# The third batch's scoring moved behind the attention, and the last experts' jobs of two batch pairs interleaved

## The chip, the cores and the metric

The kernel runs on one core of a Trainium2 chip. The metric is the device time of one execution in microseconds, as the median of several runs. An execution was also profiled; all rows below are of that one.

## The reference

Inputs are `x` (4 x 1024 x 256, float32) and a context (4 x 77 x 192). Four residual layers follow each other: cross attention with 8 heads, a feed-forward layer with two of eight experts per batch, cross attention with 16 heads, and the layer that the change touches, in which each expert chooses its tokens:

```
logits = einsum('bsd,de->bse', x, Wg) + bg          # 16 experts, x is layer-normalised
pv = transpose(softmax(logits, axis=-2), (0, 2, 1))  # softmax over the 1024 tokens
vals, idx = top_k(pv, 64)                            # each expert takes 64 tokens of a batch
h = relu(tok @ w1 + b1); h = relu(h @ w2 + b2); h = h @ w3 + b3   # 256 x 256 each, tok = x[b, idx]
outputs = zeros.at[b, idx].add(h * vals)
```

The result is the residual stream plus these outputs.

## The kernel before, in words

Everything up to the second attention is left as it is. The core's engines (TensorE for matmuls and turns, VectorE, ScalarE, GpSimd, and SyncE for the DMA queue) each run a list of instructions in written order; semaphores join them.

**The second attention** (`attention_phase`, name `a1`) is a loop of steps (line 979 for TensorE, 1081 ScalarE, 1207 VectorE, 1311 GpSimd). A unit is 128 tokens by 8 heads; there are 64 units, 16 for each batch, and a step `s` scores unit `s` while later parts of earlier units run: turning the probabilities at lag 2, the product with the values at lag 3 (`attend`), the residual at lag 4, statistics at lags 6 to 9. GpSimd normalises the probabilities (line 1278), and splits them into a high and a low half (line 1284).

**The choice** (`Choice`) is threaded through these steps. For a finished batch ScalarE normalises the rows (line 439), SyncE sends them to DRAM for the later gathers, TensorE turns them in four pairs of tiles (`turn_pair`, line 456), ScalarE copies the pairs, TensorE scores them in two halves (`logits`, line 476), and VectorE takes the scores (`take`, lines 487, 489). Two batches make a pair `q`: batches 0 and 1 are pair 0, batches 2 and 3 pair 1. Once both batches of a pair are scored, eight rounds on VectorE (`round`, lines 501 to 507) find 8 values each; rows and values are widened (`widen_rows`, line 536; `widen_values`, line 530), TensorE turns the wide tile (`turn_wide`, line 545), VectorE merges both halves of the tokens (`choose`, lines 552 to 565; line 560 makes the row numbers that a gather needs), ScalarE takes exponentials, and `weigh` (lines 576 to 582) makes the gate weights. In this kernel batches 0, 1 and 2 are scored in the attention's steps, and all of pair 0's choice up to `choose` ends in step 65, where GpSimd also issues the first four gathers (`fetch_first`). Batch 3 is normalised by VectorE and scored among the first expert jobs; pair 1's choice follows there.

**The experts** (`experts_phase`). A job `k` is a pair and an expert: 128 tokens (64 of each of two batches). GpSimd gathers them (`fetch`, line 1805), TensorE turns them (`turn`, line 1895), two layers with relu (lines 1909, 1958) and a last one (line 1919) follow in steps, VectorE scales the result into an output slot (line 1988), and GpSimd adds it to the output in DRAM by an accumulating scatter (`add_out`, line 2018). An add waits until the previous add **of the same pair** has landed (`ex.added[q]`), as two experts may have chosen the same token. A job's turn needs its gather, and a gather needs a free slot of ten. GpSimd does gathers and adds in the order of two lists: `ADDS` and `FETCHES`.

The jobs' order is: pair 0's experts 0 to 11, then experts 12 to 15 for both pairs in turn, then pair 1's experts 11 down to 0. So jobs 20 to 31 are all of pair 1, and the first of pair 1 is job 13. The adds of pair 1 begin as the tenth of the list (`ADDS`: 0 to 7, 13, 8, 15, 9, ...).

Of the kernel before, what the change touches and what calls it, by code (L numbers as in the profile page):

```python
# [22 lines left out]
P = 128  # L23
# [20 lines left out]
ROUNDS1, JOBS1, SLOTS1, FETCHED1 = K1 // 8, 2 * E1, 8, 10  # L44
# [14 lines left out]
class Program:  # L59


    def __init__(self, nc, ctx):
# [24 lines left out]
        with ExitStack() as over:  # L87
            self.xg = self.sb("f1.xg", [P, FETCHED1, D], F32, over)
            self.acts = self.sb("f1.acts", [P, 3, 2, KD * P], F32, over)
# [495 lines left out]
def attention_phase(pr, block, name, heads, kT, vT, bo_in, load=None, front=None, after=None, choice_constants=None,  # L585
                    choice=None, fetch_first=None):
# [25 lines left out]
    CHOICE_ROUNDS = (51, 53, 55, 57, 59, 61, 63, 64) if choice else ()  # L612
    SUMS_AT, LAST_ROUND_AT, MERGE_AT = (54, 64, 65) if choice else (-1,) * 3
# [14 lines left out]
    with ExitStack() as ctx:  # L628
# [253 lines left out]
        def _(pe):  # L882
# [96 lines left out]
            for s in range(STEPS):  # L979
# [33 lines left out]
                if s == MERGE_AT:  # L1013
                    pe.wait_ge(choice.xT_copied, 4 * (B - 2) + 3)
                    choice.turn_wide(pe, 0, pr.bank[MISC[1]])

        @block.scalar
        def _(act):
# [62 lines left out]
            for s in range(max(UNITS + LAG_T, len(uses))):  # L1081
# [22 lines left out]
                if s < UNITS:  # L1104
                    exp(s)
                if t in NORMALISED_AT:
# [4 lines left out]
                if s == LAST_ROUND_AT:  # L1111
                    choice.widen_values(act, 0)
# [11 lines left out]
        def _(dve):  # L1124
# [82 lines left out]
            for s in range(STEPS):  # L1207
# [26 lines left out]
                b, t = choosing(s)  # L1234
                if t == 1:
                    choice.shift(dve, b, rstd_done)
                if t in (5, NT + 1):
# [3 lines left out]
                if s == LAST_ROUND_AT:  # L1241
                    choice.widen_rows(dve, 0)
                if s == MERGE_AT:
                    choice.choose(dve, 0, pr.bank[MISC[1]])
# [26 lines left out]
        def _(pool):  # L1271
# [39 lines left out]
            for s in range(STEPS):  # L1311
# [4 lines left out]
                if s == MERGE_AT:  # L1316
                    fetch_first(pool)
# [442 lines left out]
class Experts:  # L1760


    OUT, EARLY, ALONE = 8, 4, 12
    JOBS = [(0, e) for e in range(ALONE)] + [(q, e) for e in range(ALONE, E1) for q in range(2)] + [(1, e) for e in reversed(range(ALONE))]
# [44 lines left out]
    def fetch_first(self, pool):  # L1809
        for k in range(self.EARLY):  # L1810
            self.fetch(pool, k)


def experts_phase(pr, block, att, choice, ex, y_out, w1_in, w2_in, w3_in):
# [295 lines left out]
```

## Time and profile before

| what | value |
|---|---|
| median of 3 runs | 1074.16 us (1073.64 to 1076.38) |
| the profiled execution | 1075.77 us |
| its span | 1074.0 us |
| busy in the span: TensorE, VectorE, ScalarE, GpSimd | 992.5, 707.0, 508.0, 508.6 us |
| mean TensorE clock granted | 0.965 of full |

The span is the time from the first to the last instruction that the profiler recorded. The second attention's steps run from about 600 to 928 us, the expert jobs from there to 1033 us, and the last adds to the end. In the timeline's rows the columns are: start in us, duration in us, engine, line of the kernel, operation, written tile <- read tiles, shape, count, and in brackets the idle time ahead with what ended it.

### The profile page before, as it was taken

The numbers are of one execution on the slowest core, as the hardware profiler recorded it, in microseconds if no ns is written. First come the engines' busy times: TensorE is split into PE (matmuls) and PEld (weight loads), VectorE is DVE, ScalarE is ACT, GpSimd is POOL, SyncE is SP. The second block draws the span as 40 slices with busy tenths as digits, with TensorE's granted clock in tenths as the row PEclk, the third lists the DMA queues.
The fourth block names the chain that finished last, engine by engine and source line by source line (L and its number), as shares of the span: only waits on it lengthen the run. The fifth ranks groups of instructions, "written<-read, shape, count | busy, mean of one in ns | idle before, by whom it ended". The sixth has DMA issues, their size and how long they took to land.

```text
span 1074.0 us, 19917 instructions
## 1 busy us (share of the span) xinstructions
PE 992.5 (92%) x7304; PEld 897.8 (84%) x7304; DVE 707.0 (66%) x1561; ACT 508.0 (47%) x1104; POOL 508.6 (47%) x559
## 2 busy tenths in 40 slices
PE   8799999799999999999999799999999999699940
PEld 5699989687899999999999699998998999599940
DVE  3688978894768566676744677876876889682210
ACT  4666657542434333243322555667657656254410
POOL 1477858595020010011000376775775776637852
PEclk9999999899999999999999799999999999899975
DMA  9000002200220120202200010100200206484532
GB/s 309 2 2 2 2 1 79 79 2 1 79 79 9 71 80 0 78 0 79 79 8 1 1 60 1 41 2 2 79 2 2 79 2 204 149 255 84 112 47 24
DMA packets 49943, 58.73 MB, mean 55 GB/s; under 512 B 5048, under 2 KB 46144, under 8 KB 49856
## 3 DMA queue, kind: packets, MB, share of 16 engines
q1 hardware_dynamic: 43712, 49.17, 13.6%
q0 software_dynamic: 6144, 8.39, 4.5%
q8 instruction: 55, 0.90, 0.3%
q14 instruction: 32, 0.26, 0.1%
HBM read 44.97 MB, written 12.58 MB: 54 GB/s over the span
## 4 chain that ended last, share of the span: by engine, by line
PE 64%; DVE 6%; POOL 4%; DMA 2%; issue 2%; ACT 1%; POOLq 0%; DVEq 0%
PE banks L1505 15%; PE banks L1488 15%; PE banks L929 9%; PE banks L951 9%; PE banks L1909 4%; DMA out<-f1.yo,f1.rows 2%; PE banks L941 2%; PE banks L1919 2%; PE banks L764 2%; POOL f0.acc L1737 1%; PE banks L772 1%; POOL f0.scaled L1734 1%; DVE f1.idx L505 1%; PE banks L939 1%; PE banks L456 1%
## 5 line engine op out<-in xcount | busy, mean ns | idle before, releaser
L1582 ACT ACTIVATE f0.hid<-banks,f0.b 128x512 f32<-128x512 f32 x128 | 87.9, 687 | 239.4 <-PE banks L1488 231.0
L1505 PE MATMUL banks<-f0.w_hi,f0.h_hi 128*128 128x256 f32 x512 | 146.8, 287 | 1.6 <-DVE f0.h_lo L1636 1.6
L1505 PE MATMUL banks<-f0.w_lo,f0.h_hi 128*128 128x256 f32 x512 | 143.7, 281 | 0.0
L1505 PE MATMUL banks<-f0.w_hi,f0.h_lo 128*128 128x256 f32 x512 | 143.7, 281 | 0.0
L1634 DVE CAST f0.h_hi<-f0.hid 128x512 fp32r<-128x512 f32 x128 | 59.1, 462 | 116.8 <-ACT f0.hid L1582 116.5
L1284 POOL TENSOR_TENSOR a1.pT_lo<-a1.pT,a1.pT_hi 128x640 fp32r<-128x640 f32 x64 | 100.6, 1572 | 70.6 <-ACT a1.pT L1048 70.6
L929 PE MATMUL banks<-g_hi,xT_hi 128*128 128x308 f32 x384 | 124.7, 325 | 1.1 <-DVE xT_lo L1129 1.0
L167 POOL TENSOR_TENSOR wait_carry<-one 128x1 f32<-128x1 f32 x35 | 7.9, 225 | 246.2 <-DVE f0.xn L1617 133.0
L929 PE MATMUL banks<-g_hi,xT_lo 128*128 128x308 f32 x384 | 118.7, 309 | 0.0
L929 PE MATMUL banks<-g_lo,xT_hi 128*128 128x308 f32 x384 | 118.5, 309 | 0.0
L1278 POOL TENSOR_TENSOR a1.en<-a1.ex,a1.rc 128x512 f32<-128x512 f32 (+1 forms) x128 | 88.5, 713 | 39.6 <-DVE a1.rc L1157 37.2
L1505 PEld LDWEIGHTS banks<-f0.w_hi,f0.h_hi 128*128 128x128 f32 x512 | 96.6, 189 | 7.2 <-DVE f0.h_lo L1636 2.1
L1488 PE MATMUL banks<-xT_hi,f0.w_hi 128*128 128x512 f32 x256 | 101.8, 398 | 0.0
L1488 PE MATMUL banks<-xT_lo,f0.w_hi 128*128 128x512 f32 x256 | 101.6, 397 | 0.0
L951 PE MATMUL banks<-v_hi,a1.pT_hi 128*128 128x256 f32 x320 | 95.0, 297 | 6.7 <-DVE x_res L1165 6.7
L1505 PEld LDWEIGHTS banks<-f0.w_hi,f0.h_lo 128*128 128x128 f32 x512 | 97.9, 191 | 3.5
L1488 PE MATMUL banks<-xT_hi,f0.w_lo 128*128 128x512 f32 x256 | 100.0, 391 | 0.0
L1505 PEld LDWEIGHTS banks<-f0.w_lo,f0.h_hi 128*128 128x128 f32 x512 | 96.5, 188 | 0.0
L1636 DVE TENSOR_TENSOR f0.h_lo<-f0.hid,f0.h_hi 128x512 fp32r<-128x512 f32 x128 | 93.2, 728 | 4.4
L951 PE MATMUL banks<-v_lo,a1.pT_hi 128*128 128x256 f32 x320 | 89.7, 280 | 0.0
L951 PE MATMUL banks<-v_hi,a1.pT_lo 128*128 128x256 f32 x320 | 89.6, 280 | 0.0
L929 PEld LDWEIGHTS banks<-g_hi,xT_hi 128*128 128x128 f32 x384 | 74.2, 193 | 2.4 <-DVE xT_lo L1129 1.7
(240 smaller groups left out, 2726.7 us busy)
## 6 DMA issues: line engine op xcount, KB each, us to landing
stage<-f_w SPq DMA_DIRECT2D x16, 1024.0 KB, 6.9
f1.w<-f_w SPq DMA_DIRECT2D x30, 256.0 KB, 4.4
x_res<-x_in SPq DMA_DIRECT2D x4, 1024.0 KB, 12.3
out<-x_res SPq DMA_DIRECT2D x4, 1024.0 KB, 4.9
xn_rows<-f1.xn SPq DMA_DIRECT2D x4, 1024.0 KB, 4.9
f1.w_kv<-f_w SPq DMA_DIRECT2D x9, 256.0 KB, 6.3
f1.w_x<-f_w SPq DMA_DIRECT2D x6, 256.0 KB, 8.3
f1.w_last<-f_w SPq DMA_DIRECT2D x6, 256.0 KB, 6.2
```

The costliest lines, as they stand in the source:

```text
L764: mm = pe.matmul(pr.bank[banks[odd]][:, bass.ts(r, NC)], wqT[rows, g * GP + r, bass.ts(j, P)], kT[rows, g * GP + r, bass.ts(b, NC)], start ...
L929: mm = pe.matmul(score_bank[u % 2][:, half, :], xt[:, kd, bass.ts(t, P)], gm[p][:, kd, bass.ts(half, HALF)], start=(i == 0), stop=(i == 3 ...
L941: mm = pe.transpose(probT_bank[:, bass.ts(c, P)], now[:, bass.ts(c, P)], pr.ident[:])
L951: mm = pe.matmul(av_bank[:, 0:D], pt[:, u % 2, bass.ts(c, P)], vm[p][:, c, :], start=(i == 0), stop=(i == 3 * NCH - 1))
L1278: ins = pool.tensor_tensor(part.rearrange("p (h j) -> p h j", j=width)[:, :, 0:hi - lo], e3[:, :, lo:hi], rc[:, u % 2, :].unsqueeze(2).to_ ...
L1284: pool.tensor_tensor(pT_lo[:, u % 2, :], pT[:, u % 2, :], pT_hi[:, u % 2, :].bitcast(F32), ALU.subtract).then_inc(pT_lo_done, 1)
L1488: mm = pe.matmul(h_bank[i % 2][:], w1_of(wt, j, kd, f), xt[:, kd, bass.ts(c, CHK)], start=(n == 0), stop=(n == 3 * KD - 1))
L1505: mm = pe.matmul(y_of(i, t), ht[:, i % RING, bass.ts(t, P)], w2_of(wt, j, f), start=(f == 0 and n == 0 and t % 2 == 0), stop=(f == FT - 1 ...
L1582: act.activation(hid[:, i % 2, :], h_bank[i % 2][:], ACT.Gelu, bias=b1[:, j, f:f + 1]).then_inc(gelu_done, 1)
L1634: dve.tensor_copy(h_hi[:, i % RING, :], hid[:, i % 2, :]).then_inc(h_hi_done, 1)
L1636: dve.tensor_tensor(h_lo[:, i % RING, :], hid[:, i % 2, :], h_hi[:, i % RING, :].bitcast(F32), ALU.subtract).then_inc(h_lo_done, 1)
L1909: mm = pe.matmul(h_bank[n][:, bass.ts(m, P)], weights(k, n, kd, m * P, m * P + P), act_in(n, k)[:, bass.ts(kd, P)], start=(kd == 0), stop= ...
```

## The change

The change edits what happens from step 50 of the second attention on:

- `choosing` gets an end: TensorE's turns and scorings, ScalarE's copies and VectorE's takes run in the attention's steps for batches 0 and 1 only. Batch 2 is still normalised there (`choosing(s, B - 1)`), but turned, scored and taken behind the attention, before batch 3, which now also is scored before the first job and not among the jobs (`turn_and_score`).
- Of pair 0's eight rounds seven stay in the attention, at steps 50, 52, 55, 57, 59, 61 and 63. The eighth, the widening, the wide turn and the merging come behind it, and with them the first gather; `fetch_first` is gone.
- VectorE's order behind the attention is: eighth round, widening, batch 2's two takes, normalising batch 3, merging pair 0, batch 3's two takes, weighing pair 0, four rounds of pair 1, and then the jobs' scalings with the other rounds between them.
- The jobs' order is nine of pair 0, then groups of two of pair 1 for one of pair 0. The wide tile of pair 1 is turned in step 8 instead of 9, ahead of the turn of job 9, the first of pair 1.
- Twelve slots for gathered rows instead of ten, six output slots for each pair instead of eight. GpSimd's order is written as `AHEAD` and `TURNS`, groups of adds and then gathers; `fetch` and `add_out` are as before.

```diff
-ROUNDS1, JOBS1, SLOTS1, FETCHED1 = K1 // 8, 2 * E1, 8, 10
+ROUNDS1, JOBS1, SLOTS1, FETCHED1 = K1 // 8, 2 * E1, 8, 12
...
-    def choosing(s):
+    def choosing(s, end=B // 2):
...
-        return (b, t) if choice and 0 <= b < B - 1 else (None, None)
+        return (b, t) if choice and 0 <= b < end else (None, None)
...
-    CHOICE_ROUNDS = (51, 53, 55, 57, 59, 61, 63, 64) if choice else ()
-    SUMS_AT, LAST_ROUND_AT, MERGE_AT = (54, 64, 65) if choice else (-1,) * 3
+    CHOICE_ROUNDS = (50, 52, 55, 57, 59, 61, 63) if choice else ()
+    SUMS_AT = 54 if choice else -1
...
-    OUT, EARLY, ALONE = 8, 4, 12
-    JOBS = [(0, e) for e in range(ALONE)] + [(q, e) for e in range(ALONE, E1) for q in range(2)] + [(1, e) for e in reversed(range(ALONE))]
+    OUT, ALONE = 6, 9
+    JOBS = [(0, e) for e in range(ALONE)] + [
+        (1, 15), (1, 1), (0, 15), (1, 2), (1, 3), (0, 9), (1, 4), (1, 5), (0, 10), (1, 6), (1, 7), (0, 11),
+        (1, 8), (1, 9), (0, 12), (1, 10), (1, 11), (0, 13), (1, 12), (1, 13), (0, 14), (1, 14), (1, 0)]
...
-    SUMS_AT, WIDE_AT, EXP_AT = 4, 9, 10
-
-    ROUNDS_BEFORE = {0: (0, 1), 1: (2,), 2: (3, 4), 3: (5,), 4: (6, 7)}
-
-
-    ADDS = [*range(8), 13, 8, 15, 9, 17, 10, 19, 11, 20, 12, 21, 14, 22, 16, 23, 18, *range(24, JOBS1)]
-    FETCHES = [[k] for k in (10, 11, 12)] + [[k, k + 1] for k in range(13, 23, 2)] + [[k] for k in range(23, JOBS1)]
+    SUMS_AT, WIDE_AT, EXP_AT = 1, 8, 9
+
+    ROUNDS_BEFORE = {0: (0, 1, 2, 3), 1: (4,), 2: (5,), 3: (6,), 4: (7,)}
+
+
+    AHEAD = (*range(9), 11)
+    TURNS = (((0,), (14,)), ((1,), (17,)), ((2,), (9, 10)), ((3,), (12, 13)), ((4,), (15, 16)), ((5, 9), (18, 19)),
+             ((10,), (20, 21)), ((12, 6, 13), (22, 23)), ((15, 7), (24,)), ((16,), (25, 26)), ((18, 8, 19), (27, 28)),
+             ((21, 11, 22), (29, 30)), ((24, 14), (31,)), ((25, 17, 27, 20, 28, 23, 30, 26, 31, 29), ()))
...
-                if k == 0:
-                    pe.wait_ge(att["res_done"], att["units"])
+                if k == 1:
+                    pe.wait_ge(choice.weights_made, 2)
...
+            def turn_and_score(b):
+
+                reach(pe, choice.lg_taken, 2 * b)
+                for g in range(2):
+                    for j in range(2):
+                        choice.turn_pair(pe, b, 2 * g + j, pair_bank[j])
+                    if g:
+                        pe.wait_ge(choice.lg_taken, 2 * b + 1)
+                    choice.logits(pe, b, g, logits_bank)
+
+            turn_and_score(LAST - 1)
+            choice.turn_wide(pe, 0, wide_bank[0])
+            turn_and_score(LAST)
             turn(0)
...
+            for b in (LAST - 1, LAST):
+                for j in range(4):
+                    choice.copy_pair(act, b, j, pair_bank[j % 2])
+                if b < LAST:
+                    choice.widen_values(act, 0)
             choice.exponentials(act, 0)
...
-            choice.weigh(dve, 0, wide_bank)
+            choice.round(dve, 0, ROUNDS1 - 1)
+            choice.widen_rows(dve, 0)
+            for g in range(2):
+                choice.take(dve, LAST - 1, g, logits_bank)
             for n in range(NT):
                 choice.normalise_dve(dve, LAST, n, att["rstd_done"])
+            choice.choose(dve, 0, wide_bank[0])
             for g in range(2):
                 choice.take(dve, LAST, g, logits_bank)
+            choice.weigh(dve, 0, wide_bank[0])
...
-            for k in range(ex.EARLY, FETCHED1):
+            for k in AHEAD:
                 ex.fetch(pool, k)
-            for n, k in enumerate(ADDS):
-                add_out(k)
-                for later in FETCHES[n] if n < len(FETCHES) else ():
-                    ex.fetch(pool, later)
+            for adds, fetches in TURNS:
+                for k in adds:
+                    add_out(k)
+                for k in fetches:
+                    ex.fetch(pool, k)
```

## Rows read from the trace of the kernel before

**Rows 1.** The page: its head, and busy time by engine.

```profile
span 1074.0 us, 19917 instructions
PE 992.5 (92%) x7304; PEld 897.8 (84%) x7304; DVE 707.0 (66%) x1561; ACT 508.0 (47%) x1104; POOL 508.6 (47%) x559
```

**Rows 2.** Timeline of GpSimd, first and last of the final eight adds.

```profile
1032.86 1.55 POOL L2018 DMA_INDIRECT out<-f1.yo,f1.rows  x1 [0.30 <-DVE f1.yo L1988]
...
1064.38 1.55 POOL L2018 DMA_INDIRECT out<-f1.yo,f1.rows  x1 [2.85 <-DMA out<-f1.yo,f1.rows]
```

**Rows 3.** Waits from 920 us on: in total, times, longest.

```profile
POOL out L2018 <- DMA out<-f1.yo,f1.rows: 24.0, 11, 3.0
```

**Rows 4.** Timeline of GpSimd: an add, its gathers, the next add.

```profile
970.38 1.62 POOL L2018 DMA_INDIRECT out<-f1.yo,f1.rows  x1 [0.40 <-issue]
972.30 0.99 POOL L1805 DMA_INDIRECT f1.xg<-xn_rows,f1.rows  x1 [0.30 <-issue]
973.59 0.95 POOL L1805 DMA_INDIRECT f1.xg<-xn_rows,f1.rows  x1 [0.30 <-PE banks L1895]
975.05 1.62 POOL L2018 DMA_INDIRECT out<-f1.yo,f1.rows  x1 [0.51 <-issue]
```

**Rows 5.** Timeline of TensorE: turns of two jobs in succession, and its last matmuls.

```profile
1016.14 0.38 PE L1895 MATMUL banks<-ident,f1.xg 128*128 128x128 f32 x2
...
1019.01 0.38 PE L1895 MATMUL banks<-ident,f1.xg 128*128 128x128 f32 x2
...
1031.20 1.89 PE L1919 MATMUL banks<-f1.w,f1.acts 128*128 128x256 f32 x8
```

**Rows 6.** Timeline of VectorE at the attention's end.

```profile
917.54 1.97 DVE L536 TENSOR_SCALAR f1.wide<-f1.idx,choice_first_row 32x128 f32<-32x128 uint32 x2
...
922.93 0.29 DVE L552 COPY f1.upper_s<-banks 128x128 f32<-128x128 f32 x1 [2.19 <-PE banks L545]
...
930.78 0.18 DVE L576 TENSOR_TENSOR f1.z_half<-banks,f1.e_val 128x32 f32<-128x32 f32 x1
...
932.66 2.68 DVE L448 TENSOR_SCALAR f1.xn<-x_res,mean,rstd 128x256 f32<-128x256 f32 x8 [0.58 <-POOL rstd L1296]
```

**Rows 7.** Timeline of TensorE around the attention's end.

```profile
901.01 1.06 PE L476 MATMUL banks<-f1.xT,choice_wg 128*32 128x256 f32 x8
...
918.29 0.33 PE L939 MATMUL banks<-ident,a1.en 128*128 128x128 f32 x1
...
925.79 0.36 PE L951 MATMUL banks<-v_hi,a1.pT_hi 128*128 128x256 f32 x1 [2.90 <-DVE x_res L1165]
...
933.54 1.78 PE L456 MATMUL banks<-ident,f1.xn 128*128 128x128 f32 x8 [2.37 <-DVE f1.xn L448]
936.00 1.92 PE L476 MATMUL banks<-f1.xT,choice_wg 128*32 128x256 f32 x8 [0.69 <-ACT f1.xT L465]
...
940.04 2.20 PE L1909 MATMUL banks<-f1.acts,f1.w 128*128 128x128 f32 x16
```

**Rows 8.** Timeline of GpSimd: the last low halves, and the first gather.

```profile
920.60 1.57 POOL L1284 TENSOR_TENSOR a1.pT_lo<-a1.pT,a1.pT_hi 128x640 fp32r<-128x640 f32 x1 [1.47 <-ACT a1.pT L1048]
924.48 1.20 POOL L1805 DMA_INDIRECT f1.xg<-xn_rows,f1.rows  x1 [2.31 <-DVE f1.rows L560]
```

**Rows 9.** DMA issues from 915 to 925 us: count, us to landing.

```profile
f1.xg<-xn_rows,f1.rows POOLq DMA_INDIRECT x1, 3.0
```

**Rows 10.** Timeline of VectorE: a round's start, the scaling behind it, and a widening.

```profile
946.00 0.69 DVE L501 MAX8 f1.vals<-f1.left 64x8 f32<-64x512 f32 x1
...
948.17 0.54 DVE L1988 TENSOR_SCALAR f1.yo<-banks,choice_bias,f1.gatew 128x256 f32<-128x256 f32 x1
...
962.76 0.57 DVE L536 TENSOR_SCALAR f1.wide<-f1.idx,choice_first_row 32x128 f32<-32x128 uint32 x2
```

**Rows 11.** DMA issues from 935 to 945 us: count, us to landing.

```profile
f1.xg<-xn_rows,f1.rows POOLq DMA_INDIRECT x5, 6.3
```

**Rows 12.** Timeline of TensorE: an idle of 4.45 us in the first feed-forward layer.

```profile
212.03 0.69 PE L1474 MATMUL banks<-ident,f0.xn 128*128 128x128 f32 x2 [4.45 <-DVE f0.xn L1617]
```

**Rows 13.** Busy time by stretch; third from the end is the granted clock.

```profile
212.00:213.00 1.00, 0.97 (x4) 0.87 (x5) 0.97 (x3) 0.24 (x1) 0.91 (x3) 0.50 1.07 371
...
216.00:217.00 1.00, 1.00 (x7) 1.00 (x7) 0.92 (x2) 0.28 (x2) 0.92 (x2) 0.53 0.00 0
```

More of the change, by code:

```diff
@@ L585, in attention_phase @@
 def attention_phase(pr, block, name, heads, kT, vT, bo_in, load=None, front=None, after=None, choice_constants=None,
-                    choice=None, fetch_first=None):
+                    choice=None):
     nc = pr.nc
@@ L1105, in _ @@
                     exp(s)
+                b, t = choosing(s, B - 1)
                 if t in NORMALISED_AT:
@@ L1233, in _ @@
                     score_sub(s)
-                b, t = choosing(s)
+                b, t = choosing(s, B - 1)
                 if t == 1:
                     choice.shift(dve, b, rstd_done)
+                b, t = choosing(s)
                 if t in (5, NT + 1):
@@ L1240, in _ @@
                     choice.round(dve, 0, CHOICE_ROUNDS.index(s))
[L1241 to L1244, printed above, removed]
                 if front and s == ROUTE_AT - 2:
@@ L1807, in fetch @@
                                 ).then_inc(self.xg_in[k % FETCHED1], 16)
-    def fetch_first(self, pool):
-        for k in range(self.EARLY):
-            self.fetch(pool, k)
 def experts_phase(pr, block, att, choice, ex, y_out, w1_in, w2_in, w3_in):
@@ L1882, in _ @@
             load_weights(15, 16)
-            sp.wait_ge(ex.y_done, ex.JOBS.index((1, E1 - 1)) + 1)
+            sp.wait_ge(ex.y_done, max(ex.JOBS.index((q, E1 - 1)) for q in range(2)) + 1)
             load_weights(16, 17)
@@ L1921, in last_layer @@
                 mm.then_inc(ex.y_done, 1)
+            def turn_and_score(b):
[9 more added lines that the diff above has]
+            turn_and_score(LAST)
             turn(0)
             for s in range(JOBS1 + 2):
-                if s == 1:
-                    pe.wait_ge(choice.lg_taken, 2 * LAST)
-                    pe.wait_ge(choice.weights_made, 2)
-                    for j in range(2):
-                        choice.turn_pair(pe, LAST, j, pair_bank[j])
-                    choice.logits(pe, LAST, 0, logits_bank)
-                    for j in range(2):
-                        choice.turn_pair(pe, LAST, 2 + j, pair_bank[j])
-                if s == 2:
-                    pe.wait_ge(choice.lg_taken, 2 * LAST + 1)
-                    choice.logits(pe, LAST, 1, logits_bank)
                 if s == WIDE_AT:
-                    choice.turn_wide(pe, 1, wide_bank)
+                    choice.turn_wide(pe, 1, wide_bank[1])
                 if s + 1 < JOBS1:
@@ L1964, in _ @@
             for s in range(JOBS1 + 1):
-                if s == 1:
-                    for j in range(4):
-                        choice.copy_pair(act, LAST, j, pair_bank[j % 2])
                 if s + 1 < JOBS1:
@@ L2002, in _ @@
                 if k == 6:
-                    choice.choose(dve, 1, wide_bank)
+                    choice.choose(dve, 1, wide_bank[1])
                 if k == 9:
-                    choice.weigh(dve, 1, wide_bank)
+                    choice.weigh(dve, 1, wide_bank[1])
                 if k == Experts.ALONE:
@@ L2045, in build @@
             att = attention_phase(pr, block, "a1", HEADS[1], pr.kT[1], pr.vT[1], bo[1], after=ffn,
-                                  choice_constants=(wg, bg, first_row, b1, b2, b3), choice=choice, fetch_first=ex.fetch_first)
+                                  choice_constants=(wg, bg, first_row, b1, b2, b3), choice=choice)
             experts_phase(pr, block, att, choice, ex, y_out, w1, w2, w3)
```

13 lines of the change are left out of this document (3 added, 10 removed).

## The prediction

> **What bounds the kernel now.** I read the page first [rows 1]: 1074.0 us of span, TensorE busy for 92% of it. That share is an average, and the diff touches only the end, so I went to GpSimd's instructions in order of time behind 912 us. From 1032.86 to 1064.38 us nothing runs but eight scatter-adds of the second batch pair [rows 2]. Seven gaps in 31.52 us are 4.50 us each, and the waits say what fills them: each add waits until the one before it has landed [rows 3]. TensorE's last matmul, by its own rows, ended at 1033.1 [rows 5]. So the last 41 us of the program belong to a chain of adds of one pair, not to TensorE. Pair 0's adds and pair 1's adds are two chains that may run beside each other; the old order starts the second one at its fourteenth job and ends on twelve jobs of pair 1 in a row. Between 970 and 1020 us GpSimd itself is the limit, as it makes gathers and adds one after the other: a gather takes 1.28 us with its issue, an add 1.90, and an add with two gathers behind it 4.67 [rows 4]. A job costs TensorE 2.87 us [rows 5].
>
> The second place is the seam. Between the end of the attention's matmuls and the steady job stream (925 to 942 us) TensorE waits for VectorE, and VectorE for GpSimd's rstd [rows 6, 7].
>
> **The end of the attention.** Gone from before its last step are three pairs of turns and one scoring of batch 2, on TensorE (eight turns, two pairs, took 1.78 us at half clock, so about 0.45 us a pair at full; a scoring 1.06 us [rows 7]), 2.4 us. VectorE was nearly full there too, and loses only a take, 0.47 us. So I take 1.5 us, from 0 (VectorE sets the pace) to 2.4 (TensorE does). Two rounds of the choice move from odd steps onto even ones that also hold a setup: no row shows this pairing, a round is 2.2 us [rows 10], and I take 0, bounds -0.5 and +2. In the tail the last round (1.5, a round less its replacement [rows 10]), the widening of the rows (1.97) and the merging (1.9, from 922.93 to the next statistics at 924.84) leave VectorE [rows 6]. What is late next: before, the last probabilities were turned at 918.29, and their low halves were ready at 922.17, 3.9 us on [rows 7, 8]; the last attend began only at 925.79, as it waited for the residual behind the merging. Afterwards it begins when the low halves are ready: 922.2, less one scoring that TensorE had ahead of the turn (1.0), less 1.5, so 919.7, and the attention's matmuls end at 921.9 instead of 928.2. That is 6.3 us.
>
> **What is put behind it.** VectorE's queue there decides, as it holds everything that the new order puts ahead of batch 3. From 921.9: the residual and the statistics as before, 2.6 (from the matmuls' end at 928.2 to 930.8, where VectorE takes up the weighing [rows 6]); the eighth round without its replacement, 1.5; widening, 0.6; take, 0.45; the second scoring of batch 2, which waits for that take, 1.05; take, 0.45. So normalising batch 3 would start at 928.5, and 0.9 later if TensorE is at half clock for the scoring (1.92 against 1.06 [rows 7]): I take 929.5. Before it was 932.66 [rows 6]. Bounds 928 and 931. The batch-2 turns and scoring lie beside the statistics and GpSimd's rstd of 1.66 us, so they cost only through that queue; without this cover they would cost their 4.5 us.
>
> The widening took 1.97 us for two instructions beside a GpSimd tensor operation, and 0.57 at 962.76 with none [rows 6, 10]; here only the end of rstd is near, hence 0.6. The Trainium skill, SBUF — State Buffer, "SBUF: two separate sides", says that VectorE and GpSimd share a port pair as an exclusive lock. The two rows agree; by that rule the widening could cost 1.4 us more, if rstd is still running.
>
> The first gather was issued at 924.48, before the attention ended, and landed 3.0 us later [rows 8, 9]. Afterwards its rows exist only after normalising (2.7) and merging (1.25): 929.5 + 3.95 + 0.3 = 933.75. The weights of the later experts are then in flight. Gathers issued in such traffic before took 6.3 us [rows 11]; I take that, 940.05. Batch 3 goes as before from the start of normalising: 0.9 to the first turn, 5.3 to the first scoring's end, 7.8 to the last copy, then a half-clock scoring, 9.8 in all [rows 7]: 939.3. The first job's turn thus starts at 940.05, and one step on (copy, turn, a layer partly at half clock) the job stream is at 942.4. Before, the same place (step 1) was at 940.04 [rows 7]: TensorE's stream starts 2.4 us later.
>
> The Trainium skill, DMA: Bandwidth & Descriptors, "Anatomy of one DMA", gives about 2.0 us and the bytes at 436 GB/s; as an estimate from that page a gather of 128 KB takes 2.3 us. The quiet row with 3.0 is near it, the 6.3 in traffic is not. By that rule the first job would wait for the scoring only: 0.8 us less.
>
> **The ninth job.** VectorE gets batch 3's scores 0.45 us after 939.3, weighs the first choice (1.3) and starts its rounds at 941.1; eight rounds and four job scalings are 19 us, done at 960.1, hidden under the jobs. Step 8 starts at 942.4 + 7 x 2.87 = 962.5. It turns the wide tile, behind ScalarE's widening of the values, for which I allow 1.3 us, an estimate: 963.8. TensorE's next instruction is the turn of job 9, the first of pair 1, whose rows come from this very turn: merging 1.2, issue 0.3, gather 3.0 (quiet by then). TensorE stands still until 968.4, **4.6 us**, and all jobs queue behind. Before, pair 1's first gather had four jobs of slack. An idle of the same length is in the trace: 4.45 us ahead of 212.03, and the matmuls behind it were granted 1.2 GHz and had 2.4 GHz again only near 216.9 [rows 12, 13]. Work at half clock for 4.9 us is late by 2.45 us. Bounds 0 and 3.
>
> **The end.** Job 9's result: three steps and one job's layers behind 968.4, with the clock: 968.4 + 3 x 2.87 + 3.0 + 2.45 = 982.5, scaled and issued 983.2. From there sixteen adds of pair 1 stand in GpSimd's written order, fifteen gaps. A gap is the landing, 4.56 (4.50 alone, 4.67 with two gathers in it [rows 2, 4]), except where GpSimd has two adds and a gather in it, 1.90 + 1.90 + 1.28 = 5.08, twice. 13 x 4.56 + 2 x 5.08 = 69.4: the last add of pair 1 at 1052.6. Pair 0's last one is behind it, 1.9 later: 1054.5. Pair 1's jobs come two in three, one each 4.3 us, so results are always there; TensorE ends near 1045 and no longer matters. The output slots (six for eight) are free long before: the add that frees a slot is at least 10 us ahead. The two added fetch slots let GpSimd gather out of job order; gathers 29 and 31 still land about 1 us late, hidden. From the start of the last add to the end of the span were 9.6 us (1064.38 to 1074.0) and that stays: **1064.1 us of span, -9.9**.
>
> The profiled execution took 1075.77 us for 1074.0 of span; the median of the three runs is 1074.16. The sum gives 1065.9 for such an execution, and in terms of the median **1064.3**.
>
> **The rivals.** (a) No loss to the clock behind the standstill and a quick first gather: 2.45 + 0.8 less, 1061.1. For it: the idle may come out shorter. Against: [rows 13]. (b) The seam gains nothing, as VectorE's queue or the moved rounds take it: normalising at 932.7 to 934.5, all else as above, 1067.5 to 1069.3. For it: no row shows a round in a step with a setup. (c) Slower: on GpSimd's queue the gathers and pair 0's adds stand ahead of pair 1's, so that a landing takes longer than when it is alone. All gaps of one chain pay this: with the written order each 0.1 us more on a gap is 1.36 us at the end. At 5.3 us a gap nothing is left of the gain, at 5.5 the time is 1077. For it: gathers in traffic took twice their quiet time [rows 9, 11]. Against: the gap with two gathers in it is 4.67 [rows 4]. (d) The interleaving does not do what it says: pair 1's choice is later than its ninth job by much more than 4.6 us, because the rounds on VectorE, and with them the jobs' scaling, slip; at 5 us more, 1069.3.
>
> **How the numbers follow.** The forecast 0.60 (1062 to 1067), (a) 0.16, (b) 0.10, (d) 0.05; (c) beyond 5.4 us a gap 0.05, and between, at 5.1 to 5.4, no change 0.04. The range 1059.0 to 1070.0 leaves out the ends of (a), (b) and (d) and all of (c). About 0.3%, 3 us, is what a measurement of this kernel can tell from no change: faster 0.90, same 0.05, slower 0.05.
>
> **What would show it.** The last attend's start near 920 us; normalising of batch 3 near 929.5; the turn of job 0 near 940; a TensorE idle of 4 to 5 us ahead of job 9's turn, released by a gather, with the clock at half behind it; gaps of 4.5 to 4.7 us between pair 1's adds, each waiting for a landing; one or two adds behind TensorE's end plus about 10 us. Gaps over 5 us, or a second chain bound by results from TensorE instead of landings, would make it wrong.

## The result, and the profile after

| | before | after |
|---|---|---|
| median us, 6 runs each | 1074.58 (1072.64 to 1077.93) | 1068.95 (1065.69 to 1071.06) |
| ratio, 95% interval | | 0.9937 (0.9922 to 0.9952) |
| profiled execution, its span | 1075.77, 1074.0 | 1068.73, 1066.1 |
| mean granted clock | 0.965 | 0.973 |

The change makes the kernel faster by 0.63%, 5.6 us in the medians. The forecast was 1064.3 us in a range of 1059 to 1070. The direction is right and the time lies in the range, but only 5.6 us of the forecast 9.9 came, and the median is 4.7 us above the forecast. It is outside the 1062 to 1067 that had the chance of 0.60, and inside the 1067.5 to 1069.3 that rival (b) would have given. In the span of the profiled execution 2.0 us are missing. Most of the rest is time outside the span (2.6 us of the execution's time now, 1.8 before), and the 1.6 us by which the forecast was lowered to speak of a median. The page's head and its busy times, beside [rows 1], show that the work is the same and only its order changed.

```profile
span 1066.1 us, 19920 instructions
PE 995.8 (93%) x7304; PEld 899.5 (84%) x7304; DVE 705.5 (66%) x1561; ACT 507.8 (48%) x1104; POOL 508.0 (48%) x559
```

**What differs ahead of the change.** Up to step 50 both kernels have the same instructions, yet two executions are not at the same place there. VectorE's maximum over the scores of step 48, before and after:

```profile
837.81 0.80 DVE L1140 TENSOR_REDUCE a1.mx<-banks 128x8 f32<-128x616 f32 x1
...
838.30 0.80 DVE L1136 TENSOR_REDUCE a1.mx<-banks 128x8 f32<-128x616 f32 x1
```

The changed kernel's execution is 0.49 us behind at this point. In the thirteen profiled executions of this study the same instruction starts between 833.68 and 838.30 us. A time of one trace less the time of another holds this difference too, as large as many of the effects below. "Aligned" means that the start of this maximum, against that of before, was taken off. Aligned, the change is worth 8.4 us of span in this trace and 5.5 in a second one of the same kernel (below).

**Pair 1's chain of adds.** GpSimd's timeline: the first three adds of pair 1, with the gathers between them, and the last two adds of all, beside [rows 2] and [rows 4].

```profile
982.51 1.59 POOL L2019 DMA_INDIRECT out<-f1.yo,f1.rows  x1 [3.34 <-DVE f1.yo L1984]
984.40 1.02 POOL L1798 DMA_INDIRECT f1.xg<-xn_rows,f1.rows  x1 [0.30 <-issue]
985.72 0.99 POOL L1798 DMA_INDIRECT f1.xg<-xn_rows,f1.rows  x1 [0.30 <-issue]
987.08 1.62 POOL L2019 DMA_INDIRECT out<-f1.yo,f1.rows  x1 [0.37 <-issue]
989.00 0.98 POOL L1798 DMA_INDIRECT f1.xg<-xn_rows,f1.rows  x1 [0.30 <-issue]
990.28 0.95 POOL L1798 DMA_INDIRECT f1.xg<-xn_rows,f1.rows  x1 [0.30 <-issue]
993.60 1.61 POOL L2019 DMA_INDIRECT out<-f1.yo,f1.rows  x1 [2.36 <-DMA out<-f1.yo,f1.rows]
...
1054.67 1.55 POOL L2019 DMA_INDIRECT out<-f1.yo,f1.rows  x1 [0.87 <-DMA out<-f1.yo,f1.rows]
1056.69 1.56 POOL L2019 DMA_INDIRECT out<-f1.yo,f1.rows  x1 [0.47 <-issue]
```

Pair 1's first add stands seventh in GpSimd's list now; in `ADDS` it was the ninth. Starts of adds, sorted by the job they belong to, give a short account, not aligned. Pair 1's first add was at 988.67 before and is at 982.51 now, 6.16 earlier. Its fifteen gaps took 75.71 (988.67 to 1064.38) and take 72.16. Then one add of pair 0 follows, 2.02, which before lay far ahead. From the last add's start to the end it was 9.62 and is 9.41. So 6.16 + 3.55 - 2.02 + 0.21 = 7.9, the whole difference of the spans. Before, the first four gaps of pair 1 were 6.4 us each, because GpSimd had two adds and two gathers in each. After, twelve gaps lie between 4.34 and 5.00, two are 5.14 and 5.15, where a pair-0 add and a gather stand in them, and one is **6.52**, from 987.08 to 993.60. The waits from 920 us on (in total, times, longest) show the same shift, beside [rows 3]: GpSimd stood 24.0 us for landings before, and now

```profile
POOL out L2019 <- DMA out<-f1.yo,f1.rows: 11.7, 8, 2.4
```

as adds of pair 0 and gathers now fill the landing times of pair 1.

**The attention's end and the seam.** Timeline of TensorE, beside [rows 7]: last product with the values, the scorings of batches 2 and 3, the first job, the wide tile of pair 1, and the standstill behind it.

```profile
921.37 0.36 PE L951 MATMUL banks<-v_hi,a1.pT_hi 128*128 128x256 f32 x1 [0.60 <-DVE x_res L1161]
...
928.39 1.06 PE L475 MATMUL banks<-f1.xT,choice_wg 128*32 128x256 f32 x8 [1.31 <-DVE f1.lg L488]
...
933.39 1.92 PE L475 MATMUL banks<-f1.xT,choice_wg 128*32 128x256 f32 x8 [0.69 <-ACT f1.xT L464]
...
940.18 0.44 PE L1887 MATMUL banks<-ident,f1.xg 128*128 128x128 f32 x2 [1.14 <-DMA f1.xg<-xn_rows,f1.rows]
...
963.75 0.46 PE L544 MATMUL banks<-ident,f1.wide 64*128 64x64 f32 x4 [0.22 <-ACT f1.wide L529]
968.59 0.69 PE L1887 MATMUL banks<-ident,f1.xg 128*128 128x128 f32 x2 [4.38 <-DMA f1.xg<-xn_rows,f1.rows]
...
972.80 0.38 PE L1887 MATMUL banks<-ident,f1.xg 128*128 128x128 f32 x2
...
1031.43 0.44 PE L1887 MATMUL banks<-ident,f1.xg 128*128 128x128 f32 x2 [3.63 <-DMA f1.xg<-xn_rows,f1.rows]
...
1046.19 1.03 PE L1911 MATMUL banks<-f1.w,f1.acts 128*128 128x256 f32 x4
```

Timeline of VectorE there, beside [rows 6] and [rows 10]: a maximum over the scores in the last full step, the widening, normalising batch 3, the merging behind it, and the first round of pair 1.

```profile
910.32 0.75 DVE L1136 TENSOR_REDUCE a1.mx<-banks 128x8 f32<-128x616 f32 x1
...
927.24 0.58 DVE L535 TENSOR_SCALAR f1.wide<-f1.idx,choice_first_row 32x128 f32<-32x128 uint32 x2
...
929.89 2.66 DVE L447 TENSOR_SCALAR f1.xn<-x_res,mean,rstd 128x256 f32<-128x256 f32 x8
932.48 0.28 DVE L551 COPY f1.upper_s<-banks 128x128 f32<-128x128 f32 x1
...
940.78 0.69 DVE L500 MAX8 f1.vals<-f1.lg 64x8 f32<-64x512 f32 x1
```

And the granted clock behind the standstill, beside [rows 13] (busy time by stretch; third from the end is the clock):

```profile
966.00:968.00 2.00, 0.00 (x0) 0.00 (x0) 0.23 (x3) 0.00 (x0) 1.69 (x2) 0.98 0.20 64
968.00:970.00 2.00, 1.41 (x7) 1.42 (x8) 0.00 (x0) 0.38 (x1) 1.62 (x1) 0.50 0.22 68
970.00:972.00 2.00, 2.00 (x14) 2.00 (x14) 0.00 (x0) 0.47 (x1) 1.47 (x2) 0.67 0.68 80
972.00:974.00 2.00, 2.00 (x16) 1.85 (x16) 0.54 (x1) 0.86 (x2) 1.55 (x2) 1.00 0.37 117
```

After 4.38 us without work the clock is at its lower level (1.2 GHz) until within 970 to 972. The turn of job 10 comes 4.21 us behind that of job 9 instead of 2.87, so the loss is 1.3 us. It is not the same in every execution. The second profiled execution of the changed kernel (turns of jobs 9 and 10) has 5.60 us between them, and 3.11 to the next turn, a loss of 3.0 us behind the same standstill:

```profile
967.37 0.69 PE L1887 MATMUL banks<-ident,f1.xg 128*128 128x128 f32 x2 [4.42 <-DMA f1.xg<-xn_rows,f1.rows]
...
972.97 0.62 PE L1887 MATMUL banks<-ident,f1.xg 128*128 128x128 f32 x2
```

### The profile page after: what moved, and what is told of

Its sections match the earlier page's. It is cut to its first block, busy times and chain, and to the rows that moved or that the text cites. A ratio compares the mean times of both kernels' runs of the same rounds, so it can differ in the third digit from the quotient of the medians.

```text
span 1066.1 us, 19920 instructions
## 1 busy us (share of the span) xinstructions
PE 995.8 (93%) x7304; PEld 899.5 (84%) x7304; DVE 705.5 (66%) x1561; ACT 507.8 (48%) x1104; POOL 508.0 (48%) x559
## 4 chain that ended last, share of the span: by engine, by line
PE 62%; DVE 6%; POOL 5%; DMA 3%; issue 2%; ACT 1%; DVEq 0%; POOLq 0%
PE banks L1496 16%; PE banks L1479 15%; PE banks L929 9%; PE banks L951 9%; PE banks L1901 3%; DMA out<-f1.yo,f1.rows 2%; PE banks L941 2%; PE banks L764 2%; POOL f0.acc L1728 1%; PE banks L1911 1%; PE banks L772 1%; POOL f0.scaled L1725 1%; DVE a1.ex L1143 1%; POOL out L2019 1%; PE banks L939 1%
```

## Experiments

Ratios are to the kernel before on the same chip in the same call, with the 95% interval; two kernels were executed once only. "Step 48" is the start of that step's maximum against before, and "aligned" the span with it taken off, against the 1074.0 of before. "First" and "last" are the starts of pair 1's first add and of the last add of all, as the trace has them.

| kernel | time, ratio | span | step 48 | aligned | first | pair 1's 15 gaps | last |
|---|---|---|---|---|---|---|---|
| before | | 1074.0 | | | 988.67 | 75.7 | 1064.38 |
| changed | 1068.95, 0.9937 (0.9922 to 0.9952) | 1066.1 | +0.5 | -8.4 | 982.51 | 72.2 | 1056.69 |
| changed, again | 1069.16, 0.9939 (0.9919 to 0.9960) | 1067.3 | -1.2 | -5.5 | 982.92 | 72.8 | 1057.84 |
| seam only | 1075.40, 0.9998 (0.9981 to 1.0015) | 1073.7 | -1.7 | +1.4 | 987.98 | 76.2 | 1064.19 |
| order only | 1067.00, 0.9915 (0.9890 to 0.9941) | 1066.5 | -1.9 | -5.6 | 982.03 | 73.1 | 1057.00 |
| ten alone | 1066.07, 0.9910 (0.9882 to 0.9938) | 1065.1 | -1.6 | -7.3 | 980.74 | 72.9 | 1055.57 |
| late reload | 1070.55 (once) | 1068.1 | -1.2 | -4.7 | 983.63 | 73.0 | 1058.55 |
| own place | 1065.98, 0.9908 (0.9886 to 0.9929) | 1064.6 | -3.7 | -5.7 | 981.44 | 71.8 | 1055.13 |
| ten, gathers late | 1083.20, 1.0075 (1.0053 to 1.0097) | 1077.7 | -4.1 | +7.8 | 978.69 | 89.5 | 1068.20 |
| ten, gathers early | 1066.36, 0.9905 (0.9869 to 0.9942) | 1064.3 | -2.8 | -6.9 | 980.23 | 72.7 | 1054.86 |
| old seam, twelve alone | 1064.49, 0.9900 (0.9873 to 0.9928) | 1062.4 | -2.6 | -9.0 | 983.79 | 69.1 | 1052.88 |
| old seam, wide in step 9 | 1062.83, 0.9864 (0.9831 to 0.9897) | 1061.4 | -2.5 | -10.1 | 982.49 | 69.3 | 1051.80 |
| without the last two adds | 1065.33 (once) | 1063.4 | -0.2 | -10.4 | 984.37 | (14 gaps) 67.8 | 1053.98 |

**Seam only.** The changed kernel with the jobs and the order of adds and gathers of before.

```diff
-    OUT, ALONE = 6, 9
-    JOBS = [(0, e) for e in range(ALONE)] + [ (1, 15), (1, 1), ...
+    OUT, ALONE = 8, 12
+    JOBS = [(0, e) for e in range(ALONE)] + [(q, e) for e in range(ALONE, E1) for q in range(2)] + ...
-    AHEAD = (*range(9), 11)
+    AHEAD = range(10)
```

> The changed kernel with the jobs, adds and gathers in the order of the kernel before, and eight output slots: only the seam is changed (batch 2 scored behind the attention, first choice ended there, all of batch 3 scored before the first job). Theory 1, the gain comes from the interleaved order of the jobs: the seam alone moves the job stream 2 to 2.5 us later than before, as the first gather only leaves at 934 us, and this shifts the adds at the end by as much: 1 to 3 us slower than the kernel before. Theory 2, the shorter end of the attention brings part of the gain: 2 to 4 us faster than before.

The medians show no difference: 0.1 us, with an interval from 2.0 us faster to 1.6 slower. The 2 to 4 us faster of theory 2 did not come; the lower part of theory 1, 1 to 1.6 us slower, is not excluded. TensorE's last matmuls, by its timeline in this kernel, start at

```profile
1033.59 1.89 PE L1909 MATMUL banks<-f1.w,f1.acts 128*128 128x256 f32 x8
```

This is 2.4 us behind those of before [rows 5], and 4.1 us aligned. Little of it reaches the end. Aligned, pair 1's first add is 1.0 us later than before and the last add of all 1.5 us. The adds from 988 to 1014 are paced by GpSimd, which was busy 23.96 of 30 us from 987 to 1017 (24.21 before), with issue intervals in the rest. The last add:

```profile
1064.19 1.55 POOL L2017 DMA_INDIRECT out<-f1.yo,f1.rows  x1 [2.93 <-DMA out<-f1.yo,f1.rows]
```

**Order only.** The opposite: the kernel before with the new jobs, slots and lists, and the wide tile in step 8.

```diff
-    SUMS_AT, WIDE_AT, EXP_AT = 4, 9, 10
+    SUMS_AT, WIDE_AT, EXP_AT = 4, 8, 9
-    ADDS, FETCHES = ...
+    AHEAD = (*range(ex.EARLY, 9), 11)
+    TURNS = (((0,), (14,)), ((1,), (17,)), ((2,), (9, 10)), ...
```

> The kernel before with the new order of jobs, adds and gathers, twelve fetch slots, six output slots, and pair 1's wide turn in step 8; the attention and the seam are as before (batch 2 scored in the attention's steps, first gathers at 924 us). Theory 1: the turn of job 9 has to wait for pair 1's choice, whose rounds end at 962.3 in the trace of before and at 959.8 in the changed one, but the wide turn stands in step 8 in both, so job 9's turn is at 968 to 969 us as in the changed kernel, and the end is the same within 1 us: 6 to 8 us faster than before. Theory 2: the seam carries a part, and this kernel is only 2 to 4 us faster than before.

The order alone brings all of the gain, 8.3 us in the medians where 6 to 8 were expected. Aligned, its TensorE turns job 8 some 2.3 us ahead of the changed kernel's. This is lost again at the wide tile, which waits for VectorE's rounds and widening. The standstill is the same, and the clock behind it costs 2.9 us:

```profile
961.71 0.43 PE L544 MATMUL banks<-ident,f1.wide 64*128 64x64 f32 x4 [2.86 <-DVE f1.wide L535]
966.54 0.69 PE L1899 MATMUL banks<-ident,f1.xg 128*128 128x128 f32 x2 [4.41 <-DMA f1.xg<-xn_rows,f1.rows]
```

So the move of batch 2's scoring behind the attention, the larger part of the diff, is worth nothing that these runs can tell from zero, with either order. An effect of a microsecond or two either way stays open. The jobs' order, GpSimd's lists and the slots were changed together here, and no run parts them.

**Ten alone.** The changed kernel with ten jobs of pair 0 first: TensorE has one job to do while pair 1's first gather lands.

```diff
-    OUT, ALONE = 6, 9
+    OUT, ALONE = 6, 10
-    AHEAD = (*range(9), 11)
+    AHEAD = (*range(10), 12)
```

(and the lists renumbered)

> The changed kernel with ten jobs of pair 0 ahead of the first of pair 1 instead of nine, and the adds and gathers renumbered to match. Theory 1, the standstill of TensorE ahead of the first pair-1 job and the half clock behind it delay that pair's first add: the idle shrinks from 4.4 to about 1.5 us, the clock stays at 2.4 GHz, the first add of pair 1 starts at 979.5 to 981 us instead of 982.5, and GpSimd has one pair-0 add less to do after its order has become full: 2 to 4 us faster than the changed kernel. Rival: the chain of adds is bound by landing and by GpSimd's written order alone, and the job more ahead costs what the standstill gives back: the same within 1 us.

The standstill is down to 1.36 us, and the clock stays at 1.00 from 964 to 972:

```profile
968.10 0.44 PE L1887 MATMUL banks<-ident,f1.xg 128*128 128x128 f32 x2 [1.36 <-DMA f1.xg<-xn_rows,f1.rows]
```

```profile
966.00:968.00 2.00, 0.74 (x4) 0.31 (x2) 0.54 (x1) 0.38 (x1) 1.39 (x3) 1.00 0.22 66
968.00:970.00 2.00, 1.90 (x17) 1.90 (x18) 0.00 (x0) 0.86 (x2) 1.70 (x2) 1.00 0.23 66
```

Pair 1's first add is 1.8 us earlier, but this execution was already 2.1 us ahead at step 48. Aligned, the first add is 0.3 us later than in the first execution of the changed kernel and 1.8 us earlier than in the second. The long gap is now 7.29. Its interval overlaps the changed kernel's, so this gain is not settled; what is shown is that the half clock belongs to the standstill.

**Late reload and own place.** Expert 0's weights give way to expert 15's, and are loaded again once both of expert 15's jobs are done. That was 20 jobs in before and is 12 in the changed kernel. SyncE's queue has the transfer of 768 KB in the changed kernel inside the gap of 6.52:

```profile
987.35 1.42 SPq L1844 DMA_DIRECT2D f1.w<-f_w  x3
```

One kernel holds it back to 20 jobs, another keeps expert 15 in a place of its own, with no reload.

```diff
-            sp.wait_ge(ex.y_done, max(ex.JOBS.index((q, E1 - 1)) for q in range(2)) + 1)
+            sp.wait_ge(ex.y_done, 20)
```

> The changed kernel, but the reload of expert 0's weights (768 KB) waits for 20 jobs instead of 12, so it runs at about 1013 us instead of 988 us. In the changed kernel the gap between two adds of pair 1 beside it is 6.5 us, where its neighbours are 4.6. Theory 1, the transfer's traffic delays the landing of adds: the gap at 987 goes to about 4.6 and one near 1013 to 1017 grows by 1 to 2 us; the end stays within 1 us. Rival, the long gap has another cause (results that come late, or gathers on the same queue): it stays at 987 to 993.

```diff
-    LOADS = [0, 1, 2, 3, 4, 10, 11, 12, 5, 6, 7, 8, 9, 13, 14, 15, 0]
+    LOADS = [0, 1, 2, 3, 4, 10, 11, 12, 5, 6, 7, 8, 9, 13, 14, 15]
-        w_last = pr.sb("f1.w_last", [P, 2, WC1], F32, ctx)
+        w_last = pr.sb("f1.w_last", [P, 3, WC1], F32, ctx)
-            load_weights(16, 17)
```

> The changed kernel with a place of its own for expert 15's weights, so that expert 0's are loaded once and nothing is reloaded among the jobs. Theory 1, pair 1's adds form a chain that sets the end, and every delay of a landing counts in full: the 6.5 us gap becomes 4.6, and the last add comes about 2 us earlier, 1054 to 1055.5. Rival, the delay is taken up later, since GpSimd or the results of late jobs set the pace of the last adds: the end is the same within 0.5 us.

With the late reload the gap at 988.25 is 4.67, and the long one follows the transfer (issued at 1011.43): 1011.84 to 1018.40, 6.56. The last row names VectorE's result as what ended the wait, but this job's result was written at 1011.44 for 0.54 us, long before; what was left to wait for is the landing of pair 1's add ahead of it.

```profile
1011.84 1.62 POOL L2019 DMA_INDIRECT out<-f1.yo,f1.rows  x1 [0.48 <-issue]
1013.76 1.58 POOL L2019 DMA_INDIRECT out<-f1.yo,f1.rows  x1 [0.30 <-issue]
1018.40 1.56 POOL L2019 DMA_INDIRECT out<-f1.yo,f1.rows  x1 [3.06 <-DVE f1.yo L1984]
```

Without a reload the same gap is 4.62:

```profile
986.12 1.62 POOL L2016 DMA_INDIRECT out<-f1.yo,f1.rows  x1 [0.48 <-issue]
...
990.74 1.61 POOL L2016 DMA_INDIRECT out<-f1.yo,f1.rows  x1 [0.46 <-issue]
```

So the transfer is the cause of the long gap, 1.9 us of it, wherever it lies. At the end less than that is seen. Own place has its fifteen gaps 1.0 shorter than the changed kernel of the same call, since two others are 5.28 and 5.66. Its first add came 1.5 earlier, but its execution was 2.6 us ahead at step 48 already; aligned, its span is only 0.2 us shorter. The medians differ by 3.2 us, and the intervals still overlap. So the gap is shown, and what it is worth at the end is not settled. The changed kernel once more, to have it beside these:

> The changed kernel once more, beside the three that follow, so that all four share one chip: 0.991 to 0.996 of the kernel before; in its trace the gap of about 6.5 us between adds beside the reload, and the last add near 1056.7.

**Ten alone with its own place, gathers late and early.** The first list puts a gather pair behind every second group, right ahead of its need:

```diff
+    TURNS = (..., ((22,), (27, 28)), ((23, 12), ()), ((25,), (29, 30)), ((26, 15), (31,)), ...
```

> Ten jobs of pair 0 first, no reload, and GpSimd's order rewritten so that between two adds of pair 1 stand either two gathers or one add of pair 0, never both. Theory 1: first add of pair 1 at 980 to 981, fifteen gaps of 4.6 us, last add at 1049 to 1051: 5 to 7 us faster than the changed kernel. Rival, GpSimd is full and the written order does not matter: 1 to 3 us faster, as with ten jobs alone.

This was slower than the kernel before; both expectations, 5 to 7 and 1 to 3 us faster than the changed kernel, missed. The last gathers stand behind the adds of jobs 25 and 26, and an add in front of a gather stands until its job's result exists. TensorE's list has the last layer of job 26 behind the turn of job 29, so the add of job 26 needs the gather written just ahead of it. GpSimd and TensorE then take turns instead of overlapping; GpSimd's timeline:

```profile
1028.79 1.02 POOL L1798 DMA_INDIRECT f1.xg<-xn_rows,f1.rows  x1 [0.30 <-issue]
1030.12 0.98 POOL L1798 DMA_INDIRECT f1.xg<-xn_rows,f1.rows  x1 [0.30 <-issue]
1037.45 1.62 POOL L2016 DMA_INDIRECT out<-f1.yo,f1.rows  x1 [6.35 <-DVE f1.yo L1981]
...
1041.25 1.02 POOL L1798 DMA_INDIRECT f1.xg<-xn_rows,f1.rows  x1 [0.30 <-DMA out<-f1.yo,f1.rows]
1050.51 1.57 POOL L2016 DMA_INDIRECT out<-f1.yo,f1.rows  x1 [8.24 <-DVE f1.yo L1981]
```

TensorE stands 5.58 and 4.70 us for gathers there. Pair 1's gaps are 7.11, 10.51 and 13.06. The second list puts the same gathers some adds earlier. It also moves five adds of pair 0 by one place and exchanges the last two adds of all (jobs 27 and 31); everything else is the same kernel. In the late list the add of job 31 stood behind two of pair 0, a gap of 8.27. It started at 1068.20, 1.9 us behind the add of job 27, and this much of the end is the exchange.

```diff
-             ((22,), (27, 28)), ((23, 12), ()), ((25,), (29, 30)), ((26, 15), (31,)), ...
+             ((20,), (27, 28)), ((22, 9), ()), ((23,), (29, 30)), ((25, 12), (31,)), ...
```

> The kernel with ten jobs of pair 0 first, no reload and a rewritten order for GpSimd, with only that order changed again: every gather from 19 on now stands behind an add at least six jobs older than itself (where the slower order had gather 29 behind add 25 and gather 31 behind add 26), the pattern of one add of pair 0 or two gathers between two adds of pair 1 is kept as far as that allows. Theory 1, in the slower order the jobs ran in lockstep with GpSimd (an add waits for a job's result, the job's later steps for a gather behind that add): gaps over 5 us vanish, last add at 1050 to 1053, 5 to 7 us faster than the changed kernel, some 17 us faster than the slower order. Rival, ten jobs first leave too little of pair 0 between the adds of pair 1, and the slow end stays: within 5 us of the slower order.

1.7% faster than the late list (0.9905 to 1.0075), some 18 us, where 17 were expected. The long gaps are gone with the turn-taking, so that was the cause of all but the 1.9 us. Gaps of 5.35 to 5.75 are left, where none over 5 was expected, and the forecast 5 to 7 us against the changed kernel came out as some 3.7 by the ratios, with intervals that overlap.

**The old seam with more jobs alone.** The order-only kernel with twelve jobs alone, own place, groups of three of pair 1 for one of pair 0, and the wide tile in step 10; then the same with the wide tile in step 9.

```diff
-    OUT, EARLY, ALONE = 6, 4, 9
+    OUT, EARLY, ALONE = 6, 4, 12
-    SUMS_AT, WIDE_AT, EXP_AT = 4, 8, 9
+    SUMS_AT, WIDE_AT, EXP_AT = 4, 10, 11
```

> The seam of the kernel before (batch 2 scored in the attention, four gathers issued there), twelve jobs of pair 0 first, pair 1's wide turn in step 10, no reload, and the same kind of order for GpSimd. Pair 1's choice is ready near 961.7 as in the run with the new order on the old seam, and TensorE has work until about 965. Theory 1, the chain of pair 1 begins with the choice and the seam is worth nothing: first add of pair 1 at 978 to 980, last add at 1047 to 1050, 7 to 9 us faster than the changed kernel and at least as fast as the one with ten jobs first. Rival, the new seam is needed for an early chain: slower than that one by 2 us or more.

```diff
-    SUMS_AT, WIDE_AT, EXP_AT = 4, 10, 11
+    SUMS_AT, WIDE_AT, EXP_AT = 4, 9, 10
-             ..., ((5,), (17, 18)), ((6,), (20, 21)), ((12, 7), ()), ((13,), (22, 23)), ...
+             ..., ((5,), (17, 18)), ((6, 12), (20, 21)), ((13,), (22, 23)), ((14, 7), ()), ...
```

> The kernel on the old seam with twelve jobs first, with pair 1's wide turn in step 9 instead of 10, the merging ahead of job 7's scaling instead of job 8's, and GpSimd's order shifted by two gathers. In the run before it the choice was ready while TensorE still had a step ahead of the wide turn, so the rows came 2.9 us later than they could, and the first add of pair 1 stood behind two gathers. Theory 1, the chain of sixteen adds sets the end and counts from the first one: first add of pair 1 at 980.5 to 982 instead of 983.8, fifteen gaps of 4.6, last add at 1050 to 1051.5, 2 to 3 us faster than that run. Rival, that run's end was already set by pair 0's adds or by the last gathers: the same within 1 us.

With the wide tile in step 10 the first add of pair 1 came at 983.79, not at 978 to 980, and the gain on the changed kernel was 4.7 us in the medians, not 7 to 9. With step 9 the first add was at 982.49 and the last at 1051.80, each half a microsecond or less behind its expectation; against the kernel with step 10 it is 1.7 us faster in the medians, with overlapping intervals, where 2 to 3 were expected. The last is the fastest kernel of this study, 1062.83 us (1061.83 to 1063.59), 1.4% under the kernel before, and its interval lies below the changed kernel's. Its first turn of pair 1 waits 0.21 us, and pair 0's last add is ahead of pair 1's, so that no 2 us are added behind the chain:

```profile
span 1061.4 us, 19917 instructions
```

```profile
982.49 1.58 POOL L2019 DMA_INDIRECT out<-f1.yo,f1.rows  x1 [1.87 <-DVE f1.yo L1989]
...
1051.80 1.55 POOL L2019 DMA_INDIRECT out<-f1.yo,f1.rows  x1 [1.13 <-DMA out<-f1.yo,f1.rows]
```

Its first add of pair 1 is where the changed kernel's is, and 3.0 us later when aligned. So it does not win by an earlier chain. What it wins is in the chain: 69.3 us for fifteen gaps instead of 72.2, and the 2.0 of pair 0's add, together 4.9 us, of which the span shows 4.7 (the tail is 0.2 longer).

**Without the last two adds.** The changed kernel without the adds of jobs 31 (pair 1) and 29 (pair 0).

```diff
-             ((24, 14), (31,)), ((25, 17, 27, 20, 28, 23, 30, 26, 31, 29), ()))
+             ((24, 14), (31,)), ((25, 17, 27, 20, 28, 23, 30, 26), ()))
```

> The changed kernel without the last add of each pair (jobs 31 and 29 are computed, but not added to the output). If two chains of landings set the end, it comes one gap earlier, 4.4 to 4.7 us; if GpSimd's own time for issuing sets it, twice 1.9, 3.8 us or less; if a late transfer or TensorE does, 0 to 1 us.

The last add comes 69.61 us behind the first of pair 1 instead of 74.18 (982.51 to 1056.69), or 74.92 in the changed kernel's second execution: two adds less, one on each chain, bring 4.6 to 5.3 us. This is one landing, not the 3.8 us of two issues, so the chains of landings set the end. The spans alone would not have shown it: they are 2.7 and 3.9 us shorter, as this one execution had its first add of pair 1 at 984.37, 1.9 and 1.5 us later.

## Why the prediction came out as it did

**Right.** The bound: the end is a chain of adds of one pair, and the time follows from where that chain begins and what a link takes. The last experiment shows that a link is worth a landing, and the order-only kernel that the gain is there. Many places came within a microsecond: normalising batch 3 at 929.89 (forecast 929.5), the first gather at 934.02 (933.75), the turn of job 0 at 940.18 (940.05), the wide turn at 963.75 (963.8), the standstill 4.38 us until 968.59 (4.6 until 968.4), pair 1's first add at 982.51 (983.2), from the last add to the end 9.4 (9.6). Aligned, these starts are 0.5 us earlier each. The second execution agrees up to the standstill (normalising at 929.4, aligned), but its first add of pair 1 is at 984.1, by the clock.

The first gather was taken at 6.3 us, in traffic, and job 0 waited for it 1.14 us until 6.16 us behind its issue. The Trainium skill's sum for a gather (DMA: Bandwidth & Descriptors, "Anatomy of one DMA", an estimate of 2.3 us) would have had it landed long before. The row in like traffic was the better guide.

The widening, taken at 0.57 without GpSimd beside it, took 0.58 although GpSimd's rstd was running for its first 0.3 us. By the exclusive lock of the Trainium skill (SBUF — State Buffer, "SBUF: two separate sides"), which holds for some kinds of VectorE instructions only, it could have waited for the rest of rstd; this trace shows no such wait.

**The step that failed: the length of the chain.** "13 x 4.56 + 2 x 5.08 = 69.4" measured 72.16, 2.8 us more, and this is more than the whole miss of the span (1066.1 against 1064.1). Of this 1.95 is the gap beside the reload (6.52 for 4.57). The prediction had no term for the reload, although its wait hangs on the position of expert 15's jobs, which the new order moves. Before, the reload was issued at 1001.98, where the gaps of one pair were 6.4 us because of GpSimd, so a landing that took 2 us longer could hardly show. It now lies beside a chain of bare landings. The price was not in the trace of before, but the move and the lost cover could be read from the program, which was the point at which to put up a bound. The other 0.8 is in gaps of 5.14 and 5.15 for 5.08, 5.00, 4.89 and 4.83 for 4.56, and small ones. In the second execution the chain took 72.83, 3.4 us more than forecast, of which 1.97 are beside the reload.

**"Gathers 29 and 31 still land about 1 us late, hidden"** missed in size: the turn at 1031.43 waited 3.63 us. It stayed nearly hidden: one add of pair 1 (1045.83) waited for its result 1.38 us, and its gap is 0.3 over the landing. "Results are always there" does not hold there, and TensorE ended at 1047.2, not near 1045. The slow list of the ten-alone kernel shows how near this edge was.

**The attention's end** missed by a term that was put at nothing. "I take 1.5 us" for the work taken from its last steps was right: aligned, the maximum of step 60 is 0.6 us later than before and that of the last full step, at 910.32 for 910.71, 0.9 earlier. The "I take 0" for the rounds moved onto other steps was 0.6 us, lost between steps 54 and 55 in every kernel with the new seam; the order-only kernel, with the rounds where they were, has neither the loss nor the gain. So the attention's last steps end 0.9 us earlier. That the rounds are the cause of the 0.6 is argued, as no run moves them alone. The low halves were ready 1.6 us earlier instead of 2.5, and the last product began at 921.37, 920.9 aligned, not 919.7. This was given back within the seam: from the matmuls' end (923.4) to normalising were 6.5 us and not 7.6, as TensorE's clock stayed full for the scoring of batch 2 (1.06 at 928.39, not 1.92). Two errors of more than a microsecond cancelled.

**The clock** behind the standstill: 2.45 taken, 1.3 measured in this execution, inside its bounds of 0 to 3. In the six traces with a standstill of 4.36 to 4.42 us the turns behind it lost 1.3, 2.1, 2.1, 2.2, 2.9 and 3.0 us, so the estimate was good and this execution was lucky by 1.1 us. For that reason its span lies nearer to the forecast than the chain's 2.8 us would let it.

**The rivals.** (b), that the seam gains nothing: its price (1067.5 to 1069.3) is where the median fell, but that is chance: its mechanism is not seen, as normalising began at 929.9 and not at 932.7 to 934.5. Mostly the chain's length did it. The seam-only kernel shows besides that little of the seam's time reaches the end with the old order: 4.1 us of later stream (aligned) are 1.5 us at the last add. Timing the seam to half a microsecond was care spent on the wrong part. (c) had longer landings by traffic, but from gathers and pair 0's adds. What came was one gap of fifteen, beside a reload that it did not name, and the mean gap was 4.81 for 4.63. (a) came half true, as the clock cost 1.3 us in this execution. (d) did not occur.

## What to carry to other kernels

Where results go out through accumulating transfers that must follow each other for each destination, count that chain from its first link with the bare landing as price, keep its links bare of other work, and let the shorter chains end first. An early start alone does not decide: the fastest kernel here began its long chain no earlier than the changed kernel. Go through all transfers whose trigger is a position in the list that is reordered, the reloads too, and ask what covers them at their new place. In a queue that holds both the fetches and the stores of the same stream, write each fetch several stores ahead of the one that needs its result, or the two engines will take turns. And before times of two traces are compared, find an instruction ahead of the change and see how far apart it is in them: here up to 4.6 us, more than most of what was tried.

## What the runs showed that was not expected

- A load of 768 KB lengthens one add's landing gap from 4.6 to 6.5 us (6.52, 6.53, 6.55, 6.56 in four traces, 6.73 and 7.29 in two more), by the same amount at 987 us and at 1011 us.
- Two lists that differ in where some gathers stand, and by a little in the adds, differ by 1.7% in time; in the slow one single gaps were 10.5 and 13.1 us with a landing of 4.5.
- A standstill of 4.36 to 4.42 us cost 1.3 to 3.0 us more by the clock, in six traces; one of 1.36 us left it at 1.00.
- Executions of programs that are the same up to step 50 were up to 4.6 us apart there.
